# A graph network's node stage reads a prepared copy of x, with the messages in edge order computed in the same loop

## The edit

x is copied to the output array by 50 plain transfers issued in the ranking stage. A new stage, `last_rows`, goes through the edges in source order, computes each source node's true row and stores it over the copy, less the constant that every node gets; its normalised rows go to DRAM as a table. The stage over all nodes then reads the output array in place of x, and its bias enters by a product with the rows of `m.pick`. In the same loop the messages are made in edge order (destination order): the normalised rows are gathered from the table by source position, multiplied by relation, gate and degree scale, sent through the message product, and summed over equal destinations in groups of four tiles. The sums are added to the output once the node rows that a group needs are stored, which `need` and `progress` count. Relation rows are gathered in edge order in the counting stage. Degree lookups leave the ranking stage and become indirect loads in the two further layers, where the test for the first edge of a destination in its group is made too. The stages `messages` and `add_messages` are gone.

```diff
@@ count_nodes
+        @block.gpsimd
+        def _(g):
+            for t in range(TILES):
+                gather_relation(g, m, t, rel, t % RELS, t // RELS, rel_in, rel_out, gate_kept)
         @block.sync
         def _(sp):
+            for t in range(TILES):
+                store_relation(sp, m, t, rel, t % RELS, t // RELS, rel_in, rel_out)
+            for q in range(RELS):
+                sp.wait_ge(rel_out[q], len(range(q, TILES, RELS)) * 16)
             sp.wait_ge(table_ready, 1)
@@ rank_and_layer0
-                    for n in range(4):
-                        last = pe.matmul(ps[:, 5, u * LO:u * LO + LO], hotT[:, 2 * u + n % 2, :], m.cnt[:, n // 2, n % 2, :],
+            def copy_nodes(c, q, turn):
+                a.dma_start(m.out[bass.ds(c * COPY, COPY), :], m.x[bass.ds(c * COPY, COPY), :]).then_inc(m.copied, 16)
@@ layers
+                for t in range(TILES):
+                    to = (m.src_info, m.dst_info)[n]
+                    g.indirect_dma_start(out=to[:, t, :], out_offset=None, in_=m.node_table,
+                                         in_offset=bass.IndirectOffsetOnAxis(ap=m.gidx[:, n, t:t + 1], axis=0)).then_inc(looked_up, 16)
                 g.wait_ge(cout_done, l * 16)
...
+                    for u in (2 * half, 2 * half + 1):
+                        t = c * 2 + u - 2 * half
+                        to = u * (u + 1) // 2 * P
+                        last = v.scalar_tensor_tensor(junk_k[:, to:to + u * P + P], keys[:, k, 0:u * P + P], m.numbers[:, bass.ds(t, 1), 1],
+                                                      first_to[:, GW - P - u * P:GW], ALU.is_equal, ALU.mult,
+                                                      accum_out=before[:, bass.ds(t, 1)])
@@ last_rows (new): GpSimd, ScalarE, VectorE per chunk c
+            g.wait_ge(m.copied, CHUNKS * 16)
+            for c in range(CHUNKS):
+                g.wait_ge(x2_ready, c + 1)
+                for u in range(2):
+                    t = 2 * c + u
+                    g.indirect_dma_start(out=m.out, out_offset=bass.IndirectOffsetOnAxis(ap=m.last_src[:, t:t + 1], axis=0),
+                                         in_=base[:, c % LD, u, :], in_offset=None,
+                                         bounds_check=N - 1, oob_is_err=False).then_inc(scattered[c % LD], 16)
...
+            steps(CHUNKS, (2, features), (0, normalise), (1, root))
...
+            def add_row(c):
+                v.wait_ge(x_ps, c + 1)
+                v.wait_ge(loaded[c % LD], (c // LD + 1) * 16)
+                if c >= 2:
+                    v.wait_ge(h_ready, c - 1)
+                if c >= LD:
+                    v.wait_ge(scattered[c % LD], c // LD * 32)
+                x = xrow[:, c % LD, :, :]
+                chain(v.tensor_tensor(x2[:, c % 2, :, :], ps[:, c % 2, :].rearrange("p (u k) -> p u k", u=2), x, ALU.add))
+                v.tensor_tensor(base[:, c % LD, :, :], ps[:, 2 + c % 2, :].rearrange("p (u k) -> p u k", u=2), x, ALU.add).then_inc(x2_ready, 1)
+                for u in range(2):
+                    last = v.bn_stats(stats[:, u, :], x2[:, c % 2, u, :])
+                chain(last)
+                for u in range(2):
+                    last = v.bn_aggr(mv[:, c % 2, u, :], stats[:, u, :])
+                last.then_inc(mv_ready, 1)
...
+            steps(CHUNKS, (1, add_row), (0, scales))
@@ nodes_and_messages (new): GpSimd, TensorE, VectorE
+            for n in range(GROUPS):
+                g.wait_ge(sum_ready, n + 1)
+                if n > 0:
+                    g.wait_ge(added[(n - 1) % 2], ((n - 1) // 2 + 1) * GT * 16)
+                turns = g.value_load(m.need[0:1, n:n + 1], min_val=1, max_val=TURNS)
+                g.wait_ge(progress, turns)
...
+            def products(c, b):
+                pe.wait_ge(hT_ready, 2 * c + b + 1)
+                if c >= 1:
+                    pe.wait_ge(res_ready, 2 * (c - 1) + b + 1)
+                pe.matmul(ps[:, 2 + b, :].rearrange("p (g k) -> p g k", g=2), m.pick[:, :], twice, start=True, stop=True)
...
+            for s in range(-1, TURNS):
+                if s + 1 < TURNS:
+                    turn_h(s + 1, 0)
+                if s + 1 in CHUNK_AT:
+                    turn_messages(CHUNK_AT[s + 1])
+                if s >= 0:
+                    products(s, 0)
+                if s + 1 < TURNS:
+                    turn_h(s + 1, 1)
+                if s in CHUNK_AT:
+                    message_products(CHUNK_AT[s])
+                if s >= 0:
+                    products(s, 1)
+                if s in GROUP_AT:
+                    sum_equal(GROUP_AT[s], (0,))
+                if s - 1 in GROUP_AT:
+                    sum_equal(GROUP_AT[s - 1], (1,))
+                if s - 2 in GROUP_AT:
+                    sum_equal(GROUP_AT[s - 2], (2, 3))
...
+            for s in range(-3, TURNS):
+                if 0 <= s + 2 < TURNS:
+                    scales(s + 2)
+                if s - 1 in CHUNK_AT:
+                    plus_bias(CHUNK_AT[s - 1])
+                if s + 3 < TURNS:
+                    add_constant(s + 3, 0)
+                    add_constant(s + 3, 1).then_inc(row_ready, 1)
+                if s >= 0:
+                    results(s, 0)
+                if s + 3 < TURNS:
+                    v.wait_ge(row_ready, s + 4)
+                    statistics(s + 3).then_inc(stats_ready, 1)
+                if s + 3 in CHUNK_AT:
+                    times_relation(CHUNK_AT[s + 3])
+                if s + 1 in GROUP_AT:
+                    compare(GROUP_AT[s + 1])
+                if s >= 0:
+                    results(s, 1)
+                if s + 3 < TURNS:
+                    v.wait_ge(stats_ready, s + 4)
+                    aggregate(s + 3)
```

More of the change, by code:

```diff
@@ L27 @@
 RT = 125
+ROWS = 4 * P
+TURNS = -(-N // ROWS)
+COPY = N // CHUNKS
+GT = 4
+GROUPS = TILES // GT
+GW = GT * P
 BIG = 2.0 ** 127
@@ L100, in staged, with steps @@
         at(s)
+def steps(total, *work):
+    ahead = max(a for a, _ in work)
+    for s in range(-ahead, total - min(a for a, _ in work)):
+        for a, step in work:
+            if 0 <= s + a < total:
+                step(s + a)
 def settle(eng, m):
@@ L197, in program @@
             run(layers)
-        run(all_nodes)
-        run(messages)
-        run(add_messages)
+        m.cb = sb("cb", [P, 2, D], F32)
+        m.terms = sb("terms", [P, 2, D], BF16)
+        m.pick = sb("pick", [P, P], BF16)
+        run(last_rows)
+        run(nodes_and_messages)
 def setup(nc, m):
@@ L871, in layers @@
     t2 = sb("t2_l", [P, 8, 2], F32)
+    keys = summed[:, :, :, :].rearrange("p q h e -> p q (h e)")
+    junk_k = maxima[:, :, :, :].rearrange("p q h e -> p (q h e)").bitcast(BF16)
+    first_to = junk[:, 0, :, :].rearrange("p h e -> p (h e)")
+    before = sb("before_l", [P, TILES], F32)
+    keys_in = [sem(f"keys_in{q}") for q in range(2)]
+    looked_up = sem("looked_up")
+    compared = Signal(sem("compared"), 3)
     crow = sb("crow", [P, 2, P], F32)
@@ L1198, in root @@
-            def root(j, q, turn):
-                a.wait_ge(mv_ready, j + 1)
-                a.activation(std[:, :], mv[:, :, 1], ACT.Sqrt, bias=m.eps[:, :]).then_inc(std_ready, 1)
-            def scale(j, q, turn):
-                a.wait_ge(out_ready.sem, out_ready.done(j))
-                for u in range(2):
-                    y = res[:, q, 1, u, :]
-                    last = a.activation(y, y, ACT.Copy, scale=m.meta[:, bass.ds(from_end(j) * 2 + u, 1), M_SCALE])
-                last.then_inc(y_ready.sem, 1)
@@ L1209, in _, with features @@
-            staged(a, CHUNKS, 2, (2, normalise), (1, transposed), (3, root), (4, features), (0, scale))
+            for k in range(2):
+                last = a.activation(diag[:, k, :], m.ident[:, :], ACT.Copy, scale=m.coef[:, 2, k:k + 1])
+            last.then_inc(diag_ready, 1)
+            def features(c):
+                at = bass.ds(c * CW + 1, CW)
+                for h in range(2):
+                    last = a.activation(m.feat[:, h, at], m.feat[:, h, at], ACT.Relu, bias=m.coef[:, 1, h:h + 1], scale=m.coef[:, 0, h:h + 1])
+                last.then_inc(xc_ready, 1)
@@ new lines, in root, with normalise @@
+            def root(c):
+                a.wait_ge(mv_ready, c + 1)
+                a.activation(std[:, :], mv[:, c % 2, :, 1], ACT.Sqrt, bias=m.eps[:, :]).then_inc(std_ready, 1)
+            def normalise(c):
+                a.wait_ge(ln_ready, c + 1)
+                if c >= LD:
+                    a.wait_ge(stored[c % LD], c // LD * 16)
+                for u in range(2):
+                    last = a.activation(hrow[:, c % LD, u, :], x2[:, c % 2, u, :], ACT.Relu, bias=nmr[:, c % 2, u:u + 1], scale=rstd[:, c % 2, u:u + 1])
+                last.then_inc(h_ready, 1)
@@ L1219, in turn_x, with turn @@
+            pe.matmul(ps[:, 6, 0:D], m.ones[:, :], diag[:, :, :].rearrange("p h k -> p (h k)"), start=True, stop=True).then_inc(c_ps, 1)
+            pe.wait_ge(terms_ready, 1)
+            def turn(c):
```

(154 more changed lines are left out.)

657 lines of the change are left out of this document (247 added, 410 removed).

## What the kernel has to compute

```python
h = relu(layernorm(x))
for l in range(3):                     # part 1
    e = relu((h[dst] - h[src]) @ thetas[l].T + h[src] @ phis[l].T)
    agg = where(segment_max(e, src) < -1e30, 0, segment_max(e, src))
    h = relu((agg - agg.mean(0)) * rsqrt(agg.var(0) + 1e-5) * gammas[l] + betas[l])
x = x + h
h = relu(layernorm(x))                 # part 2
r = relation_emb[edge_type]
m = clifford_linear(h[src] * r, msg_w, msg_b) * sigmoid(r @ gate_w.T + gate_b)
m = m * maximum(deg_src[src] * deg_dst[dst], 1) ** -0.5
out = x + clifford_linear(h + segment_sum(m, dst), upd_w, upd_b)
```

## Where the time went without the edit

| quantity | value |
|---|---|
| median of 3 runs | 2411.64 us (2410.34 to 2414.42) |
| profiled execution | 2416.07 us, span 2414.4 us |
| TensorE busy | 1845.5 us (76%) |
| VectorE busy | 1708.8 us (71%) |
| GpSimd busy | 1408.0 us (58%) |
| ScalarE busy | 1110.7 us (46%) |
| bytes moved | 342.54 MB, 142 GB/s on average |

### Profiler output for the unedited kernel

One profiled execution on the slowest core, in us unless ns is written; L12 is line 12 of the kernel. 1 busy time (PEld: TensorE's weight loads), 2 busy tenths in 40 slices (PEclk: granted clock), 3 DMA queues, 4 the chain that ended last, 5 costly groups with the idle time before them and its releaser, 6 DMA issues. The chain is left out here.

```text
span 2414.4 us, 41949 instructions
## 1 busy us (share of the span) xinstructions
PE 1845.5 (76%) x9624; PEld 1503.1 (62%) x9624; DVE 1708.8 (71%) x5280; ACT 1110.7 (46%) x2905; POOL 1408.0 (58%) x1579
## 2 busy tenths in 40 slices
PE   2758788788454989898878999999857777757663
PEld 2346677677333867687767787787746655645552
DVE  3966777777587457635768999999779999933441
ACT  0024444444366626662656777776545555510110
POOL 0036667666474046404648888888647677736665
PEclk9979999999655999999998999999979999988886
DMA  2014334334442468546866888888734444447664
GB/s 60 0 59 135 125 129 138 127 131 133 91 104 65 153 110 95 71 152 116 94 91 218 273 279 273 276 277 275 247 106 144 138 148 139 131 114 134 132 131 62
DMA packets 223439, 342.54 MB, mean 142 GB/s; under 512 B 45337, under 2 KB 169966, under 8 KB 223386
## 3 DMA queue, kind: packets, MB, share of 16 engines
q1 hardware_dynamic: 168986, 225.61, 30.2%
q0 software_dynamic: 54400, 116.32, 23.3%
HBM read 186.04 MB, written 158.05 MB: 143 GB/s over the span
## 5 line engine op out<-in xcount | busy, mean ns | idle before, releaser
L916 POOL DMA_INDIRECT own_rows<-projected,pidx x200 | 189.3, 946 | 294.9 <-DMA projected<-own_rows 213.2
L1453 PE MATMUL banks<-upd,wt 128*128 128x256 f32 x1568 | 355.8, 380 | 0.0
L1453 PEld LDWEIGHTS banks<-upd,wt 128*128 128x128 f32 x1568 | 291.6, 191 | 35.6
L1376 POOL TENSOR_TENSOR xs<-xs,wt 128x512 f32<-128x512 f32 x196 | 244.7, 1267 | 21.2 <-DVE h_d L1477 21.0
L1562 POOL DMA_INDIRECT out<-big,idx_a x100 | 162.2, 1622 | 115.3 <-DMA out<-big,idx_a 52.6
L1596 PE MATMUL banks<-big 128*128 128x256 f32 x600 | 169.8, 453 | 72.0 <-DVE big L1619 72.0
L1413 ACT ACTIVATE h_d<-h_d,nmr_d,rstd_d 128x256 f32<-128x256 f32 x392 | 203.4, 589 | 15.4 <-DVE nmr_d L1496 15.3
L1596 PEld LDWEIGHTS banks<-big 128*128 128x128 f32 x600 | 137.7, 233 | 104.0 <-issue 35.8
L980 PE MATMUL banks<-big,wt 128*128 (+1 forms) x800 | 192.4, 383 | 0.0
L675 PE MATMUL banks<-wt,hT 128*128 128x256 f32 x800 | 183.6, 383 | 0.0
L937 ACT ACTIVATE big<-summed_l 128x256 f32 (+1 forms) x200 | 81.5, 409 | 214.4 <-DVE summed_l L1030 214.4
(11 more groups left out here) (246 smaller groups left out, 4595.1 us busy)
## 6 DMA issues: line engine op xcount, KB each, us to landing
xs<-in_x SPq DMA_DIRECT2D x98, 512.0 KB, 4.3
out<-xs SPq DMA_DIRECT2D x98, 512.0 KB, 3.0
projected<-own_rows SPq DMA_DIRECT2D x100, 256.0 KB, 2.1
rows_f<-sorted_edges SPq DMA_DIRECT2D x50, 256.0 KB
relations<-rel SPq DMA_DIRECT2D x100, 128.0 KB, 4.1
ld<-sorted_edges SPq DMA_DIRECT2D x50, 256.0 KB, 3.2
ld<-relations SPq DMA_DIRECT2D x50, 256.0 KB, 3.4
messages<-res SPq DMA_DIRECT2D x50, 256.0 KB, 2.2
```

The lines of the kernel that those rows point to most:

```text
L916: g.indirect_dma_start(out=rows[:, 2 * q + u, :], out_offset=None, in_=m.projected, in_offset=bass.IndirectOffsetOnAxis(ap=m.pidx[:, 2 * c ...
L1376: last = g.tensor_tensor(half, half, cb[:, 1, :, :], ALU.add)
L1453: last = pe.matmul(ps[:, 4 + 2 * q + n // 2, (n % 2) * D:(n % 2) * D + D], hT[:, q, n, kh * P:kh * P + P], m.upd[:, kh, :], start=(kh == 0 ...
```

## On the chip

The kernel now needs 3.3% less time.

The changed kernel takes 2334.64 us (median of 4 runs, 2334.49 to 2334.77) against 2413.03 us beside it: a ratio of 0.967, 95% interval 0.9646 to 0.9693. The profiled span went from 2414.4 to 2332.8 us, 81.6 us less.

A forecast was written before the change was run, and what follows sets the result against it. The prediction took TensorE to bound the merged loop, and TensorE with VectorE, VectorE, and waits to bound the three old stages. Its terms, 25 + 5 - 117, gave -87 us and a forecast of 2325 us, between 2230 and 2420.

The forecast's parts named there:

- a loss of 30: Stages ahead of the last three: 25 us more in counting and 5 us lost in the layers, ranking unchanged.
- The last three stages gain 117 us: Stages over all nodes, messages and addition: 1152 us together become 1035 us in two new stages.
- The new stage of last rows takes 5 us a chunk, 265 us: Last rows: 3.2 us of VectorE work a chunk, 5 with waits for ScalarE; 50 chunks and the start make 265 us.
- The merged loop is bound by TensorE, 738 us of work and 770 us in all: Loop of 98 turns over nodes and messages: TensorE work of 738 us, 770 with stalls, start and tail.
- The allowance for stalls, start and tail: Merged loop: time added to TensorE's 738 us of work, making 770 us.
- The relation gathers add 25 us to counting: Counting stage, 90 us before: it must wait for the 100 gathers (117 us) moved into it, 25 us more.
- The copy and the lookups in ranking cancel: Ranking stage: TensorE lookups leave, the 51 MB copy shares transfers 0.40 busy before; no net change.
- The lookups in the layers hide behind stores, 5 us lost: Two further layers: the degree lookups moved there hide behind stores, costing 5 us.
- The way to a slower kernel that the prediction feared most: Ranking gathers delayed 2 to 3 us a chunk, merged loop at 9 us a turn: 2450 us; slower had chance 0.14.

## Afterwards

### Why the prediction came out near, and which of its terms were wrong

The change takes 78 us off (2413.0 to 2334.6 us). The main cause is the new form of the last three stages, which gained 203 us (1151.6 to 948.6 us in the traces), less 121 us lost in the stages ahead of them. The forecast was 2325 us, by a gain of 117 and a loss of 30. Its sum was near by luck: the gain and the loss were both forecast too small, by 86 and 91 us, and the two errors cancelled.

- *The last three stages gain 117 us.* The mechanism was right, the size was not: 203 us. Work that was taken out gave the larger part: with the same instructions but all messages behind the loop over nodes, the last stages together took 1031.9 us, still 120 less than 1151.6. The largest single piece that was tried is the backward scan of the old message stage, where VectorE was busy 340 of 382 us: the kernel before without the scan and its fills was 95 us shorter in that stage (382.1 to 286.9 us). The overlap gave the remaining 82 us (809.5 to 727.2), most of it because the adds of the message sums, which wait for one another group by group, now run beside the products of the nodes: with the messages behind the loop, these adds went on for 89 us after TensorE's last product. The prediction read that VectorE bound the old message stage and that waits bound the old addition, but it priced the new stages alone, and both too dear, as the next two points show.
- *The new stage of last rows takes 5 us a chunk, 265 us.* It took 221.4 us. VectorE's work was 133.6 us, 2.7 a chunk in place of 3.2. It does wait for ScalarE's normalising, as said, but only 44.9 us in all 50 chunks (after the first bar busy us and mean ns, after the second idle us before it and what ended that):

```profile
L1297 DVE TENSOR_TENSOR x<-banks,xrow 128x512 f32<-128x512 f32 x50 | 34.6, 692 | 69.9 <-ACT hrow L1232 44.9 <-PE banks L1261 24.9
```

- *The merged loop is bound by TensorE, 738 us of work and 770 us in all.* The first half held: without the 196 bias products the stage fell by 40.3 us, and TensorE's busy time by 40.7. The size was 43 us too high. The work took 686.5 us, because a line's busy time over its count is too dear a price: it counts the last instruction of each run at its full length, although the next line's first one begins before that time has passed. The rows of the old node stage show it: products 355.8 and transposes 108.6 us are more than the 449.2 that TensorE was busy there. In the merged loop eight product instructions follow in 1.73 us, 0.216 each in place of 0.227, and four transposes in 0.43 us, 0.108 each in place of 0.139:

```profile
2285.51 0.60 PE L1480 MATMUL banks<-ident,h_m 128*128 128x128 f32 x4
2285.94 0.38 PE L1487 MATMUL banks<-terms,pick 128*128 128x512 bf16 x1
2286.16 1.89 PE L1490 MATMUL banks<-upd,wt 128*128 128x256 f32 x8
2287.89 0.60 PE L1480 MATMUL banks<-ident,h_m 128*128 128x128 f32 x4
```

At these distances 2468 product instructions, 984 transposes and the bias come to about 683 us. The allowance for stalls, start and tail was a little small: 32 us against the 40.7 in which TensorE was idle.

- *The relation gathers add 25 us to counting.* They added 52. The step that failed is the price: the forecast took the 117 us that GpSimd was busy with these gathers in the old kernel, and let the stage end with them. In the changed kernel an issue is busy 0.95 us, is followed by 0.30 us before the next, and now and then by a wait for a free slot, so the 100 gathers ran from 57.3 to 189 us, 132 us for 96 us of busy time. The stage ended 13 us later still, after the stores of the last rows and, behind them in the same queue, the node table. Without the gathers the stage took 96.5 us.
- *The copy and the lookups in ranking cancel.* In part: +17 us. The copy costs 31 us and the TensorE lookups that were taken out give back some 17, which shows only without the copy (460.6 us against 477.9 before). The prediction gave neither of the two a price; it read only that the transfers had been busy for 0.40 of the stage. With the copy they were busy for 0.67, far from full, and the gathered rows still came later: VectorE's idle time for them was 149.9 us with the copy and 114.7 without, on one chip. The Trainium skill (DMA: Bandwidth & Descriptors, "Latency and other measured facts") says that a lighter load on the memory makes a transfer's fixed cost smaller. This pair of runs agrees in direction; whether the fixed cost or the sharing of the transfer engines made the difference is not shown.
- *The lookups in the layers hide behind stores, 5 us lost.* The step that failed is the overlap: the wait for the stores is about 110 us a layer, the 100 lookups need 125, and the gathers behind them in the same queue start late in both layers. Without the lookups the layers were 36 us shorter on one chip (532.9 to 496.8 us). The comparisons that the change puts into the first layer were not counted either. They keep VectorE busy 51 us, and without the lookups the wait in that layer was still 16 us longer than before (103.8 to 120.0 us), while the wait in the second layer, which has no comparisons, stayed (109.4 and 109.1). That fits the rest of the 53 us, but the comparisons were not run apart, so this part is inferred.

The way to a slower kernel that the prediction feared most did come in kind, but small. It had the copy delay each of the 50 chunks of ranking by 2 to 3 us and the merged loop stall at 9 us a turn; the copy cost 0.6 us a chunk, and the stage of the loop took 7.4 us a turn.

What stays open is how the rest of the work taken out, some 25 us if the scan's 95 count whole, divides among the second update product of edge rows, the messages' way through DRAM and the bias on GpSimd; only the scan was tried alone. The split into 120 and 82 us also holds for the one order of instructions that was tried without overlap.

### What to carry to other kernels

Price a run of indirect transfers by the distance between their starts, not by their busy time: here at least 1.25 us against 0.95, and 132 us against 96 for the relation gathers. In the same way, do not add up the busy times of TensorE's lines: they overlap at each change of line, and the six lines of the merged loop add up to 810 us where TensorE was busy 687. A wait at the head of a stage is free room in an engine's queue only as long as the work put there is shorter than the wait, since what stands behind it in the queue then starts late. Before crediting a merge with its overlap, ask what the merged form no longer computes: here 120 of 203 us came from that. What the overlap itself hid was mostly a chain of transfers that wait for one another.

### What the runs showed of the hardware that was not expected

In the changed kernel GpSimd's issue of an indirect load of 128 rows took 944 ns (median of 200) for rows of 16 bytes in the lookups and 946 ns for rows of 1 KB in the layers' gathers, so the size of the row made no difference. It is not always so short: the relation gathers took 1160 ns (median of 100) in the old stage over all nodes and 953 ns in the counting stage; why is not shown. An indirect store that adds took 1.55 us (median 1551 ns before, 1553 after). A copy from DRAM to DRAM of 1 MB every 9.9 us raised the share of busy transfer engines in the ranking stage from 0.41 to 0.67, far from full, and still cost 31 us there.
